# Mean and rstd rows of the layer norms in attention: spread by ScalarE instead of broadcast by TensorE

## The edit

For the layer norms of attention's steps, mean and rstd no longer pass through the rows `ems` and `eps` and a broadcast on TensorE. ScalarE squares the mean row, copies the 32 equal mean rows of each half of the tokens from PSUM to each of the four quadrants of `nm` (four copies of 32x256, twice), takes the logarithm, and writes rstd by four Exp of 32x256, twice, to the quadrants of `rs`. The first four copies stand before the y copy, the other four and the Ln between the y copy and G's evacuation, the eight Exp behind G's evacuation. The layer norm of the last y block, which is done among the first products of the second feed-forward part, and the x norm there keep the broadcasts.

```diff
 def row_ops(L):
-    return 8 if lx(2) <= L <= lx(A0) or L > lx(F2 + 1) else 1
+    return 8 if lx(2) <= L <= lx(F2) or L > lx(F2 + 1) else 1
...
 # TensorE, step N of attention
                 proj("Q", N, "wq", t_q)
                 proj("K", N, "wk", t_kk)
-                if ln:
-                    bcast_mean(L)
                 if N >= 1:
                     scores(N - 1)
                 if N >= 2:
                     outputs(N - 2)
                 if N + 1 < NN:
                     proj("G", N + 1, "wg", t_g)
-                if ln:
-                    bcast_rstd(L)
...
 # ScalarE, step N of attention
                 if ln:
-                    ln_mean(L)
-                if ln:
-                    ln_rstd(L)
+                    if j == 2:
+                        e.wait_ge(v_app, 4 * (A0 + a) + 4)
+                    elif a >= 1:
+                        e.wait_ge(v_yn, 4 * a)
+                    ln_square(L)
+                    ln_spread_mean(0)
                 if N >= 2:
                     y_evac(N - 2)
-                if ln and j == 2:
-                    ln_nm(L, v_app, 4 * (A0 + a) + 4)
-                elif ln:
-                    ln_nm(L, v_yn, 4 * a)
+                if ln:
+                    ln_spread_mean(1)
+                    ln_log(L)
                 if N + 1 < NN:
                     g_evac(N + 1)
                 if ln:
-                    ln_rs(L)
+                    ln_spread_rstd(0)
+                    ln_spread_rstd(1)
                 if extras(N) and extras(N)[0][0] == "V":
                     v_evac(extras(N)[0][1])
```

More of the change, by code:

```diff
@@ L650, in tensor @@
                 a, j = N // NJ, N % NJ
-                L = ly(a - 1) if j == 2 else lx(A0 + a + 1)
                 ln = (j == 2 and a >= 1) or j == 4
```

## The program it belongs to

```python
x = x + 0.5 * ffn(layernorm(x))      # 32 x 2048 x 1024, float32
x = x + attn(layernorm(x))
x = x + 0.5 * ffn(layernorm(x))

def ffn(x):                          # token shift, three 1024 x 1024 products
    xr, xk = mix(x, x_prev, mu_r), mix(x, x_prev, mu_k)
    return sigmoid(xr @ W_r.T) * (square(relu(xk @ W_k.T)) @ W_v.T)

def attn(x):                         # 16 heads of 64, gated linear recurrence
    q, k, v, a = x @ Wq.T, x @ Wk.T, x @ Wv.T, sigmoid(x @ Wg.T)
    h_t = a_t * h_(t-1) + k_t v_t^T;   y_t = q_t^T h_t
    return layernorm(y, gamma, beta) @ Wo.T
```

## Baseline

| what | before |
|---|---|
| median of three runs | 2766.36 us |
| profiled execution: its own time, its span | 2765.06 us, 2763.2 us |
| PE busy | 2706.4 us (98%) |
| DVE busy | 2089.2 us (76%) |
| ACT busy | 1388.4 us (50%) |
| 947 to 1897 us (attention): PE, DVE, ACT busy | 948.2, 763.2, 472.7 us of 950 |
| granted clock of TensorE there | 1.00 |
| Ln of the variance row, 64x256, mean | 508 ns |

### Its profile

The page is one execution under the profiler, slowest core; times in us unless marked ns, Lnnn a source line. Parts: engine busy times, 40 slices in busy tenths (PEclk is TensorE's granted clock), DMA queues, the critical chain, the costliest instruction groups (busy, mean ns, idle before and its releaser), DMA issues.

```text
span 2763.2 us, 54129 instructions; the slowest of 8 cores (2759.1 to 2763.2 us)
## 1 busy us (share of the span) xinstructions
PE 2706.4 (98%) x17580; PEld 1273.8 (46%) x17580; DVE 2089.2 (76%) x3570; ACT 1388.4 (50%) x2846; POOL 218.5 (8%) x365
## 2 busy tenths in 40 slices
PE   6999999999999999999999999999989999999999
PEld 2444444444444444444444444444444444444444
DVE  5777777777578877878877878877787777777775
ACT  3545555455454455444555544555534555455551
POOL 1000000000001101111101111101111000000000
PEclk9999999999999999999999999999999999999999
DMA  9747885675313233443223344233366444454442
GB/s 152 184 108 190 189 158 150 147 159 138 98 32 89 59 68 73 85 91 89 60 71 72 83 91 89 57 73 72 83 176 161 119 117 138 107 137 134 96 138 92
DMA packets 218412, 305.54 MB, mean 111 GB/s; under 512 B 77856, under 2 KB 127008, under 8 KB 217120
## 3 DMA queue, kind: packets, MB, share of 16 engines
q0 software_dynamic: 79632, 134.27, 25.1%
q1 hardware_dynamic: 138512, 167.81, 21.1%
HBM read 243.35 MB, written 109.05 MB: 128 GB/s over the span
## 4 chain that ended last, share of the span: by engine, by line
PE 93%; DVE 3%; DMA 2%; issue 2%; ACT 1%; DVEq 0%; POOL 0%; ACTq 0%; POOLq 0%
PE P L409 93%; DMA s_xb<-x 1%; DVE s_xk L990 0%; DMA x<-s_xa 0%; DVE s_xb L966 0%; DVE s_lam L1123 0%; DVE s_st L1167 0%; DVE s_hp L1153 0%; DVE s_xa L1201 0%; DVE s_k L1140 0%; DVE s_la L1125 0%; ACT s_s L769 0%; ACT s_xsq L713 0%; DVE s_d L984 0%; DMA s_xa<-x 0%
## 5 line engine op out<-in xcount | busy, mean ns | idle before, releaser
L409 PE MATMUL P<-s_xk,s_W_wkf 128*128 128x512 bf16 x2048 | 457.1, 382 | 12.2 <-DMA s_W_wkf<-wkf 6.1
L409 PE MATMUL P<-s_kact,s_W_wvf 128*128 128x512 bf16 x2048 | 447.6, 379 | 5.3 <-DVE s_tr L1010 4.7
L409 PE MATMUL P<-s_xr,s_W_wr 128*128 128x512 bf16 x2048 | 448.2, 379 | 0.6 <-DVE s_xr L994 0.6
L762 ACT ACTIVATE s_kr<-P 128x512 bf16<-128x512 f32 x256 | 149.4, 596 | 402.6 <-PE P L409 361.6
L1010 DVE SCALAR_TENSOR_TENSOR s_tr<-P,s_s 128x512 bf16<-128x512 f32 x256 | 176.0, 691 | 197.9 <-PE P L409 187.5
L409 PEld LDWEIGHTS P<-s_xk,s_W_wkf 128*128 128x128 bf16 x2048 | 198.9, 98 | 253.2 <-issue 19.0
L409 PEld LDWEIGHTS P<-s_kact,s_W_wvf 128*128 128x128 bf16 x2048 | 200.2, 98 | 247.3 <-issue 7.2
L409 PEld LDWEIGHTS P<-s_xr,s_W_wr 128*128 128x128 bf16 x2048 | 200.1, 98 | 242.2 <-issue 1.6
L409 PE MATMUL P<-s_xn,s_W_wk 128*128 128x512 bf16 x1024 | 243.1, 380 | 4.4 <-DVE s_k L1140 2.6
L769 ACT ACTIVATE s_s<-P 128x512 bf16<-128x512 f32 x256 | 148.6, 597 | 194.8 <-PE P L409 194.4
L409 PE MATMUL P<-s_xn,s_W_wq 128*128 128x512 bf16 x1024 | 242.2, 379 | 2.5 <-DVE s_q L1134 2.5
(11 more groups left out here) (101 smaller groups left out, 3457.1 us busy)
## 6 DMA issues: line engine op xcount, KB each, us to landing
s_xres<-x SPq DMA_DIRECT2D x64, 1024.0 KB, 8.3
s_xb<-x POOLq DMA_DIRECT2D x96, 512.0 KB, 8.5
x<-s_xres SPq DMA_DIRECT2D x32, 1024.0 KB, 6.8
s_xa<-x POOLq DMA_DIRECT2D x128, 256.0 KB, 3.8
x<-s_xa POOLq DMA_DIRECT2D x128, 256.0 KB, 3.8
o<-s_xres SPq DMA_DIRECT2D x32, 1024.0 KB, 4.8
s_W_wkf<-wkf POOLq DMA_DIRECT2D x1, 2048.0 KB, 22.6
s_W_wr<-wr POOLq DMA_DIRECT2D x1, 2048.0 KB, 34.2
```

Of the source, the lines that this page charges most:

```text
L409: return e.matmul(*args, skip_group_check=True, **kw)
L762: e.activation(kr[m % 2][:], P[n % 6][:, :], AF.Relu).then_inc(evF[n % 6], 1)
```

## On the chip

New time over old: 1.0172, so slower.

The kernel became slower: 2814.69 us against 2766.6 us, a ratio of 1.0172 with a 95% interval from 1.0158 to 1.0186. That is 48.1 us, where 16 were forecast, and outside the range.

The account below looks back on a forecast made before the run. TensorE was taken to bound attention, so removed matmuls are gained unless banks come back late. With 18 us lost at j = 2 and 2 us gained at j = 4: 2766.4 + 18 - 2 = 2782 us, range 2766 to 2794.

Parts of the forecast that it names:

- the V bank at j = 2: Attention step j = 2: V copy late behind ScalarE's added work, K waits 1.4 to 1.5 us; 18 us lost over fifteen steps.
- the steps with j = 4: Attention, 16 steps: scan and first O evacuation about 0.6 us later, eating about 0.3 of 0.44 us; 2 us gained.
- TensorE as the bound: In attention TensorE is busy 948 of 950 us; whatever leaves its queue is gained unless a bank comes back late.
- the 0.44 us of the broadcasts: TensorE in attention: two removed broadcasts of 0.22 us each, 31 times, gain 13.6 us; alone that gives 2752.8 us.
- The other side: V copy before K stays hidden by larger spare time or overlapping ScalarE instructions; 13.6 us won, 2753 us; faster given 0.12.

## Looking back

### Why the prediction was wrong

The prediction had the right side and a third of the size: 16 us of loss, 2782 us, where 48 were measured. Of the missing 32 us, the steps with j = 5, which it left out, are 19, the V bank at j = 2 is 6 and the steps with j = 4 are 5; the last 2 us are not placed. (The length of a step is here the distance from the first matmul of its K projection to that of the next step.)

**The main cause of the measured 48 us** is the eight small Exp that each layer norm puts into ScalarE's queue behind G's evacuation, 3.5 us in one stretch. With two of the eight left (three quarters of `rs` not renewed) and all else as changed, the kernel took 2765.6 us against 2814.69: 49 us back. It is where they stand and not their sum: with the same instructions, but the Ln and half of the Exp ahead of the y copy and the other half behind the V copy, the kernel took about 2776 us, at a granted clock of 0.994 or more, while ScalarE was busy for as long, 1525.8 against 1522.8 us.

**TensorE as the bound, and the 0.44 us of the broadcasts: right.** The prediction took 0.22 us for each broadcast, from the starts of two matmuls. With two Exp for eight, and also with the V copy moved ahead of the Exp, the step with j = 2 has no wait left; it fell from 10.33 to 9.88 us, by 0.45. All the 31 norms would have given 14 us.

**The V bank at j = 2: right in mechanism, too small.** The prediction let the V copy come late by the Exp, K wait 1.4 to 1.5 us for it, and the next G another 0.2; with the matmuls' gain that was 1.2 us lost in the steps 2 and 3 together. Measured are 1.38 + 0.24 = 1.62 us, and with the y norm alone spread by ScalarE the kernel took 2790 us, 24 us more than before and not 18. The term that was too small is ScalarE's time from the y copy to the V copy: 7.68 us, where the sum of durations gave 7.4. The missing 0.3 us lie between the starts of neighbours: 0.61 us from the y copy to the next instruction, where 0.5 were taken, 0.72 us from the Ln, where 0.6 were taken and its own duration is 0.51, and 0.04 us each at the four copies and at the Exp.

The Trainium skill, page "VectorE: DVE Perf Modes", section "The TRN2 errata — SBUF-src ops pay a fixed extra latency per instruction", gives ScalarE 224 cycles and one for each element of a partition for SBUF sources, and 172 cycles for PSUM sources, at 1.2 GHz. Worked out, an estimate, that is 400 ns for the 256 elements of the Exp and 357 ns for the copy; the profile has 413 and 359 ns. So by that rule, the trace agrees, nearly half of each small Exp is fixed cost. Eight of them take 3.47 us in a row, and the one copy of 128x512 that they replace took 568 ns.

**The steps with j = 4: wrong sign, from a term that was too small.** The prediction let the scan and the O copy come 0.6 us later and still counted 0.1 us won. The O copies came 0.86 us later (9.61 us behind K, 8.75 before), exactly as much as G's evacuation (6.09, 5.23 before), and the step grew by 0.19 us. The mean copies and the Ln ahead of G's evacuation make it late: with six of eight Exp gone, both still started at 6.09 and 9.61 us and the step was as long, 10.52 us.

**The step with j = 5: missed altogether, and the largest error, 1.19 us sixteen times, 19 us.** The prediction stopped at the first bank behind the Exp. With no V copy to delay at j = 4 it took the Exp as free, although the next instructions in the same queue are the decay exponentials of step 5. The first of them started 1.2 us after VectorE had written its input (1202.26 and 1201.04 us; the last Exp ended at 1202.23), where 0.15 us had passed before; VectorE waited for them, and the centring of x, which stands in that step only, the scan and the O copy followed as late, up to the K of step 6. With the x norm back on broadcasts the step took 10.04 us again; with its Exp moved behind the decay exponentials it took 10.74, most of the rest being a new wait of VectorE for the y copy (0.45 us).

**The other side, a V copy that stays hidden behind spare time or overlapping Exp, for 2753 us:** neither condition held. K waited for the V copy 13 times from 900 to 2000 us, for up to 1.9 us, and eight Exp took 3.47 us in a row, as long as the 3.46 us that were taken from the feed-forward part. Putting the V copy ahead of the Exp made K punctual and the next G late, 2818.94 us in all.

### What to carry to other kernels

Ahead of a change that lengthens a stretch of an engine's queue, list all that stands behind the stretch until the engine next has idle time, and compare each item's new time with its own deadline, also through a second engine; the first bank is not the last. An engine that is 50% busy over the span may have no room at the point where the work is put. When a late evacuation is suspected, shorten or divide the stretch: moving one evacuation ahead of it only moved the wait to the next bank here.

### What was not expected

VectorE, 75% busy over the span, sets the length of the step with j = 5: lateness at its second product there came through undiminished, 1.20, 1.18 and 1.19 us at the k product, the centring and the O copies, and 1.19 us at TensorE. Fewer partitions save nothing on ScalarE: in the kernel before, an Exp of 32x256 takes 414 ns and one of 64x256 416, a copy of 32x256 359 ns and one of 64x256 365. Four copies of 32x256 in a row take 1.52 us, more than two copies of 128x512 (585 ns each).
